# Layer-1 attention with V as the stationary operand in column quarters, exponentials normalised ahead of their transposes, and each activation cast placed behind its silu on ScalarE

## What was changed

Before, V was streamed against stationary exponentials, in two halves j of 128 queries (`b1_pv(b, j)`), and normalised afterwards. Now V is stationary, 32 columns for a pair of heads, and the eight products of a batch write the four 32-partition quarters of one PSUM bank, 256 queries each; the result is already transposed, so `b1_T2` and `b1_att` are gone. The denominators are summed by a new VectorE pair per unit (`b1_den`: sum and reciprocal) and multiplied in by a new GpSimd product per unit (`b1_norm`) before the transposes. The cast of each expert's activations goes from VectorE to ScalarE (`d1_high`). The orders of all four engine loops move with it: on TensorE the transposes of units 2 and 3 stand behind the first down product, the output projection earlier; TensorE's loop over full iterations is unrolled.

```diff
@@ -142,7 +142,7 @@
         NV, NK, NW = BATCH * PAIRS * 2 * VW, KC * BATCH * CTX, KC * D
         early = sb("early", [P, NV + NK + 2 * NW])
         v_blk = [early[:, 0:NV].rearrange("p (b r a v) -> p b r a v", b=BATCH, r=PAIRS, a=2),
-                 sb("v_blk1", [P, BATCH, PAIRS, 2, VW])[:]]
+                 sb("v_blk1", [P, BATCH, PAIRS, 2, DH])[:]]
         kT = [early[:, NV:NV + NK].rearrange("p (k c) -> p k c", k=KC), sb("kT1", [P, KC, BATCH * CTX])[:]]
         wk0, wv0 = (early[:, NV + NK + n * NW:NV + NK + n * NW + NW].rearrange("p (k d) -> p k d", k=KC)
                     for n in range(2))
...
@@ -576,19 +577,34 @@
                 pool.tensor_tensor(act1_low[e % 2][:].bitcast(F32R), act1[e % 2][:], act1_high[e % 2][:], ALU.subtract)\
                     .then_inc(S["act1l_set"], 1)
+            def b1_norm(b, u):
+                hold(pool, S["rden1_set"], 4 * b + u + 1)
+                s = soft[:, u, :].rearrange("p (h c) -> p h c", c=CTX)
+                pool.tensor_tensor(s, s, rden1[:, u, :, None].broadcast_to([P, 8, CTX]), ALU.mult)\
+                    .then_inc(S["norm_set"], 1)
             def layer1(b, stages=range(5)):
                 if 4 in stages:
                     d1_low(b - 4, 7)
+                if 2 in stages:
+                    b1_norm(b - 2, 0)
+                    b1_norm(b - 2, 1)
                 if 1 in stages:
                     a1_keys(b - 1)
+                if 2 in stages:
+                    b1_norm(b - 2, 2)
                 if 0 in stages:
                     a1_rstd(b)
-                if 3 in stages:
-                    for e in range(6):
+                if 2 in stages:
+                    b1_norm(b - 2, 3)
+                if 3 in stages:
+                    for e in range(5):
                         d1_low(b - 3, e)
                 if 2 in stages:
                     b1_rstd(b - 2)
                 if 3 in stages:
+                    d1_low(b - 3, 5)
                     d1_low(b - 3, 6)
             pool.wait_ge(S["kT_set"], 4)
@@ -774,13 +790,13 @@
             def b1_softT(b, u):
                 at_least(act, S["soft_T"], 4 * b + u + 1)
-                at_least(act, S["pv_mm"], ST * (BATCH + b))
+                at_least(act, S["pv_mm"], ST * BATCH + b)
                 act.activation(softT[:, u, :], banks[SOFT_BANK[u]][:, :], ACT.Copy).then_inc(S["softT_set"], 1)
             def b1_attT(b):
-                at_least(act, S["att_T"], BATCH + b + 1)
+                at_least(act, S["pv_mm"], ST * BATCH + b + 1)
                 at_least(act, S["o_mm"], BATCH + b)
-                act.activation(attT[:].rearrange("p k s -> p (k s)"), banks[0][:, :], ACT.Copy)\
+                act.activation(attT[:].rearrange("p k s -> p (k s)"), banks[4][:, :], ACT.Copy)\
                     .then_inc(S["attT_set"], 1)
             def c1_hT(b):
@@ -798,7 +814,14 @@
                 at_least(act, S["act1_set"], E1 * b + e - 1)
                 act.activation(silu1[e % 2][:], banks[5 + e % 2][:, 0:SEQ], ACT.Silu).then_inc(S["silu1_set"], 1)
+            def d1_high(b, e):
+                at_least(act, S["act1_set"], E1 * b + e + 1)
+                at_least(act, S["down1_mm"], E1 * b + e - 1)
+                act.activation(act1_high[e % 2][:].bitcast(F32R), act1[e % 2][:], ACT.Copy).then_inc(S["act1h_set"], 1)
             def layer1(b, stages=range(5)):
+                if 4 in stages:
+                    d1_high(b - 4, 7)
                 if 2 in stages:
                     b1_exp(b - 2, 0)
                     b1_exp(b - 2, 1)
@@ -814,21 +837,25 @@
                     b1_softT(b - 2, 1)
                 if 3 in stages:
                     d1_silu(b - 3, 0)
+                    d1_high(b - 3, 0)
                     d1_silu(b - 3, 1)
                 if 1 in stages:
                     a1_q(b - 1)
+                if 3 in stages:
+                    d1_high(b - 3, 1)
+                    d1_silu(b - 3, 2)
                 if 2 in stages:
                     b1_softT(b - 2, 2)
                     b1_softT(b - 2, 3)
                 if 3 in stages:
-                    for e in range(2, 5):
+                    d1_high(b - 3, 2)
+                    d1_silu(b - 3, 3)
+                if 2 in stages:
+                    b1_attT(b - 2)
+                if 3 in stages:
+                    for e in range(4, 8):
+                        d1_high(b - 3, e - 1)
                         d1_silu(b - 3, e)
-                if 2 in stages:
-                    b1_attT(b - 2)
-                if 3 in stages:
-                    d1_silu(b - 3, 5)
-                    d1_silu(b - 3, 6)
-                    d1_silu(b - 3, 7)
                 if 2 in stages:
                     c1_hT(b - 2)
...
@@ -1135,7 +1162,7 @@
             def b1_T(b, u):
-                at_least(pe, S["soft_set"], 4 * b + u + 1)
+                at_least(pe, S["norm_set"], 4 * b + u + 1)
                 if u == 0:
                     at_least(pe, S["logit1_set"], b)
                 else:
@@ -1146,26 +1173,20 @@
                     mm = pe.transpose(banks[SOFT_BANK[u]][:, P * r:P * r + P], soft[:, u, P * r:P * r + P], ident)
                 mm.then_inc(S["soft_T"], 1)
-            def b1_pv(b, j):
-                at_least(pe, S["softT_set"], 4 * b + 2 * j + 2)
-                at_least(pe, S["att_set"], ST * (BATCH + b) + j)
+            def b1_pv(b):
+                at_least(pe, S["softT_set"], 4 * b + 4)
+                at_least(pe, S["attT_set"], BATCH + b)
+                probs = softT.rearrange("p (j m) (g s) -> p m g j s", j=ST, g=4)
                 for r in range(PAIRS):
-                    mm = pe.matmul(banks[4][:, 2 * VW * r:2 * VW * r + 2 * VW],
-                                   softT[:, 2 * j + r // 4, P * (r % 4):P * (r % 4) + P],
-                                   v_blk[1][:, b, r].rearrange("p a d -> p (a d)"), start=True, stop=True)
+                    m, g = r // 4, r % 4
+                    mm = pe.matmul(banks[4][32 * g:32 * g + 32, SEQ * m:SEQ * m + SEQ],
+                                   v_blk[1][:, b, r].rearrange("p a d -> p (a d)"), probs[:, m, g], start=True, stop=True)
                 mm.then_inc(S["pv_mm"], 1)
-            def b1_T2(b):
-                at_least(pe, S["att_set"], ST * (BATCH + b) + ST)
-                if not (isinstance(b, int) and b == BATCH - 1):
-                    at_least(pe, S["q_set"], 2 * BATCH + b + 2)
-                for j in range(ST):
-                    for k in range(KC):
-                        mm = pe.transpose(banks[0][:, SEQ * k + P * j:SEQ * k + P * j + P], att[:, j, P * k:P * k + P], ident)
-                mm.then_inc(S["att_T"], 1)
             def b1_o(b):
                 at_least(pe, S["attT_set"], BATCH + b + 1)
+                if b < BATCH - 1:
+                    at_least(pe, S["q_set"], 2 * BATCH + b + 2)
                 for j in range(ST):
                     for k in range(KC):
                         mm = pe.matmul(banks[0][:, D * j:D * j + D], attT[:, k, P * j:P * j + P], wo1[:, k, :],
@@ -1232,28 +1253,26 @@
                     b1_T(b - 2, 1)
                 if 1 in stages:
                     a1_q(b - 1)
+                if 3 in stages:
+                    d1_down(b - 3, 0)
+                    d1_gu(b - 3, 2)
                 if 2 in stages:
                     b1_T(b - 2, 2)
                     b1_T(b - 2, 3)
-                    b1_pv(b - 2, 0)
-                if 3 in stages:
-                    d1_down(b - 3, 0)
-                    d1_gu(b - 3, 2)
+                if 3 in stages:
                     d1_down(b - 3, 1)
                     d1_gu(b - 3, 3)
                 if 2 in stages:
-                    b1_pv(b - 2, 1)
+                    b1_pv(b - 2)
                 if 3 in stages:
                     d1_down(b - 3, 2)
                     d1_gu(b - 3, 4)
                 if 2 in stages:
-                    b1_T2(b - 2)
+                    b1_o(b - 2)
                 if 3 in stages:
                     d1_down(b - 3, 3)
                     d1_gu(b - 3, 5)
                     d1_down(b - 3, 4)
-                if 2 in stages:
-                    b1_o(b - 2)
                 if 3 in stages:
                     d1_gu(b - 3, 6)
                     d1_down(b - 3, 5)
@@ -1273,7 +1292,7 @@
                 if b == 3:
                     pe.wait_ge(S["wparts_set"], 2)
                 layer1(b, range(b + 1))
-            with pe.Fori(5, BATCH) as b:
+            for b in range(5, BATCH):
                 layer1(b)
             for b in range(BATCH, BATCH + 4):
                 layer1(b, range(b - BATCH + 1, 5))
...
@@ -1649,15 +1667,14 @@
                 dve.tensor_tensor(soft[:, u, :].rearrange("p (h c) -> p h c", c=CTX), src,
                                   great[:, u, :, None].broadcast_to([P, 8, CTX]), ALU.subtract).then_inc(S["sub_set"], 1)
-            def b1_att(b, j):
-                at_least(dve, S["pv_mm"], ST * (BATCH + b) + j + 1)
```

(72 more changed lines are left out.)

## The computation

```python
# x: (8, 256, 256), ctx: (8, 64, 256); 16 query heads of 16, 4 key/value heads
x = x + _L1_xattn_ref(_layernorm(x), ctx, ctx, mask, Wq, Wk, Wv, Wo)
x = x + _L1_ffn_ref(_layernorm(x), router_gate, expert_gate_up, expert_down)
...
    scores = jnp.einsum('bqghd,bkgd->bghqk', Q, K) + m * rel   # 64 keys per head
    w = jax.nn.softmax(scores, axis=-1)
    out = jnp.einsum('bghqk,bkgd->bqghd', w, V)
    return out.reshape(b, q_len, 256) @ Wo
...
    # L1 experts: 8 experts, the best two weighted, silu(gate) * up, down
```

## Where the time went without the edit

| what | value |
|---|---|
| median of 3 runs | 728.97 us |
| profiled execution | 729.36 us, span 727.6 us, mean granted TensorE clock 0.799 |
| PE / PEld busy over the span | 590.6 us (81%) / 497.3 us (68%) |
| DVE / ACT / POOL busy over the span | 422.0 us (58%) / 180.6 us (25%) / 263.9 us (36%) |
| 561.00 to 595.70 us, one full iteration of layer 1 (34.70 us) | PE 33.92, PEld 29.21, DVE 26.98, ACT 12.35, POOL 9.71 us busy; granted clock 1.00 |
| POOL, 128x512 f32 elementwise (L562) | 1047 ns each |
| POOL, low part of an activation (L576) | 733 ns each |
| ACT silu of 128x256 (L799) | 383 ns each |

### One profiled run, no edit

One profiled execution on the slowest core, in us unless ns is written; L12 is line 12 of the kernel. 1 busy time (PEld: TensorE's weight loads), 2 busy tenths in 40 slices (PEclk: granted clock), 3 DMA queues, 4 the chain that ended last, 5 costly groups with the idle time before them and its releaser, 6 DMA issues.

```text
span 727.6 us, 11314 instructions
## 1 busy us (share of the span) xinstructions
PE 590.6 (81%) x3480; PEld 497.3 (68%) x3480; DVE 422.0 (58%) x1271; ACT 180.6 (25%) x391; POOL 263.9 (36%) x323
## 2 busy tenths in 40 slices
PE   6488899999996686747574076999999999999995
PEld 4377779888885574646463035697988888887985
DVE  2335767866775532212224563778787877868574
ACT  0212222232221112111121022415242424242330
POOL 4022312213222066777777452233222223222222
PEclk9765666566555588776887567899999999999998
DMA  6386110100011248575743341000000000000000
GB/s 182 93 283 204 34 33 0 33 32 14 17 32 32 70 134 215 133 194 135 198 74 51 69 132 58 1 2 15 1 15 2 14 0 14 1 15 16 1 15 15
DMA packets 34575, 46.93 MB, mean 65 GB/s; under 512 B 6830, under 2 KB 28342, under 8 KB 34534
## 3 DMA queue, kind: packets, MB, share of 16 engines
q1 hardware_dynamic: 24998, 35.47, 15.2%
q0 software_dynamic: 7680, 10.33, 8.2%
q10 hardware_dynamic: 1856, 0.63, 0.4%
HBM read 32.47 MB, written 13.92 MB: 64 GB/s over the span
## 4 chain that ended last, share of the span: by engine, by line
PE 32%; DMA 12%; issue 10%; POOL 6%; DVE 4%; ACT 1%; POOLq 1%; SPq 0%; DVEq 0%; ACTq 0%
PE bank L91 5%; PE bank L93 5%; PE bank L92 5%; DMA sum_scratch<-y_b,give 4%; PE bank L1131 4%; DMA sum_scratch<-y_a,give 4%; DMA sum_scratch<-x_all,give 3%; PE bank L1153 3%; PE bank L1171 2%; POOL act_low L576 2%; POOL sum_scratch L524 1%; DMA late<-sum_scratch 1%; PE bank L1133 1%; PE bank L1146 1%; POOL prob L510 1%
## 5 line engine op out<-in xcount | busy, mean ns | idle before, releaser
L576 POOL TENSOR_TENSOR act_low<-act,act_high 128x256 fp32r<-128x256 f32 x64 | 46.9, 733 | 112.5 <-DVE act_high L1740 112.5
L91 PE MATMUL bank<-hT,gu_all_cut 128*128 128x256 f32 x256 | 74.6, 291 | 0.0
L92 PE MATMUL bank<-hT_low,gu_all_cut 128*128 128x256 f32 x256 | 71.7, 280 | 0.0
L896 PEld LDWEIGHTS bank<-early,prob 128*128 128x128 f32 x256 | 55.4, 332 | 2.0 <-DVE prob L1343 2.0
L896 PE MATMUL bank<-early,prob 128*128 128x34 f32 (+1 forms) x256 | 55.3, 403 | 1.3 <-DVE prob L1343 1.3
L93 PE MATMUL bank<-hT,late_cut 128*128 128x256 f32 x192 | 53.6, 279 | 0.0
L799 ACT ACTIVATE silu<-bank 128x256 f32<-128x256 f32 x64 | 23.8, 383 | 115.4 <-PE bank L93 115.3
L1752 DVE SCALAR_TENSOR_TENSOR delta<-bank,share_c,delta 128x256 f32<-128x256 f32 x112 | 48.8, 476 | 1.7 <-PE bank L93 1.1
L91 PEld LDWEIGHTS bank<-hT,gu_all_cut 128*128 128x128 f32 x256 | 48.1, 188 | 2.0 <-issue 1.8
L92 PEld LDWEIGHTS bank<-hT_low,gu_all_cut 128*128 128x128 f32 x256 | 48.2, 188 | 0.2
L1736 DVE TENSOR_TENSOR act<-silu,bank 128x256 f32<-128x256 f32 x64 | 26.8, 419 | 35.0 <-ACT silu L799 34.4
(11 more groups left out here) (237 smaller groups left out, 1488.3 us busy)
## 6 DMA issues: line engine op xcount, KB each, us to landing
late<-in_gu SPq DMA_DIRECT2D x8, 768.0 KB, 4.8
late<-in_down SPq DMA_DIRECT2D x8, 384.0 KB, 4.9
x_all<-in_gu SPq DMA_DIRECT2D x4, 768.0 KB, 4.8
sum_scratch<-zrow SPq DMA_DIRECT2D x18, 128.0 KB, 2.3
x_all<-in_x SPq DMA_DIRECT2D x8, 256.0 KB, 2.7
gu_all<-in_gu SPq DMA_DIRECT2D x8, 256.0 KB, 7.7
sum_scratch<-x_all SPq DMA_DIRECT2D x8, 256.0 KB, 2.1
rows_scratch<-h_rows SPq DMA_DIRECT2D x8, 256.0 KB, 2.2
```

The costliest lines, as they stand in the source:

```text
L91: pe.matmul(out, left[0].bitcast(F32R), right[0].bitcast(F32R), start=start, stop=False)
L92: pe.matmul(out, left[0].bitcast(F32R), right[1].bitcast(F32R), start=False, stop=False)
L576: pool.tensor_tensor(act1_low[e % 2][:].bitcast(F32R), act1[e % 2][:], act1_high[e % 2][:], ALU.subtract)\
L896: mm = pe.matmul(banks[PV_BANK[j]][:, 2 * VW * r:2 * VW * r + 2 * VW], prob[:, r % 4, r // 4, P * j:P * j + P], v_blk[0][:, b, r].rearrang ...
```

## Measured

Run time went up by 5.6%.

The changed kernel took a median of 772.02 us (four runs, 771.24 to 775.94) beside 729.69 us before: 1.0555 times as long, 95% interval 1.0495 to 1.0616. It is slower, and above the forecast range of 735 to 765 us.

The account below looks back on a forecast made before the run. TensorE, busy 33.92 of 34.70 us per iteration, counts unless something arrives later; a later first down product and the work behind it add 2.7 to 5.2 us, 15 to 33 over seven batches: 747 us, 80% range 735 to 765.

Parts of the forecast that it names:

- about 3.1 us later: First activation product on VectorE: delayed about 3.1 us per iteration, and the first down product, which needs it, too.
- TensorE would idle ahead of the first down product: TensorE before the first down product: idles some 5 us, its former filling work now standing behind that product.
- if the quarters overlap: New value product on TensorE: 0.9 us if the four column quarters overlap fully; -0.4 us behind the down product.
- VectorE's small router steps: VectorE ahead of the first activation product: the prediction names no added time for these steps.
- the idle time was taken to cost only itself: TensorE's gap of some 5 us: the prediction names no further cost of idling, such as a lower clock.
- four sums and reciprocals of 0.95 us each: VectorE ahead of the first activation product: each estimated 0.95 us with hand-over, 3.8 us in all.
- nearly solid with 0.69 us idle: VectorE from first maximum to first activation product before the change: 11.95 us with only 0.69 us idle.
- the two transposes and the value product: TensorE: they used to fill the wait ahead of the first down product and now stand behind it.
- no overlap: New value product on TensorE: 3.4 us one after the other; +2.1 us behind the first down product.
- The casts: Casts leaving VectorE: with the earlier output projection, may give back 0.5 us or so.
- The first attention iteration: Iteration without experts: gains a few us from the shorter tail.

## Review

### Why the prediction was wrong

The prediction said slower, 747 us with a range of 735 to 765, because the first activation product of an iteration would come about 3.1 us later and TensorE would idle ahead of the first down product. Direction and place were right. The size was not: 772.02 us, 1.0555 times the time before.

The main cause: TensorE stands idle for 6.48 us in a full iteration ahead of the first expert's down product, and runs at half clock after it. An iteration grew from 34.77 to 41.28 us, seven times, which is the whole loss. Several lists of work end almost together ahead of that gap, and nothing is left on TensorE to fill it.

Of the 6.51 us, 4.69 lie ahead of the first down product, where 3.1 were forecast, and 1.82 behind it, where -0.4 was forecast if the quarters overlap, as they did. Two terms of the sum failed: VectorE's small router steps were taken at their old price, and the idle time was taken to cost only itself. Beside them, the path was wrong: VectorE's list is not the only one that sets the first activation product.

- **The sums on VectorE.** The prediction priced the delay as four sums and reciprocals of 0.95 us each. Each cost about 0.9 us, so this term was sized well. Of the 11.95 us from the first maximum to the activation product, which it called nearly solid with 0.69 us idle, VectorE was busy for 9.64; now the stretch takes 16.51 us, 14.41 of them busy, so the gaps between its steps took up almost nothing of the new work. The sums are not the cause alone: with them left out the kernel still took 770.28 us (1.0534).
- **The hold-up in small steps beside GpSimd.** The prediction took VectorE's five router steps at their old price. From the first to the last they now take 3.4 us instead of 1.8. A product of 128x2 elements, 0.16 us in all iterations before, took 0.97 us beside GpSimd's second normalising product; two of 128x16 took 1.07 us together instead of 0.26 and one more 0.81 instead of 0.18, beside two GpSimd products that the kernel before had too. The prediction had no term for these 1.5 us, about the difference between 3.1 and 4.6. They are read from the traces; no run took them away alone, and with all normalising left out the five steps still took 2.6 us.
- **The chain that was missed.** The change also moves the router's weights ahead of the fourth maximum. The fourth exponential, two copies, a table load of 1.28 us and the first silu stand behind that maximum in ScalarE's fixed order, and in the changed kernel VectorE waits 0.41 us for that silu after its own list is done. So with the sums out the product could come only 1.24 us earlier (17.27 us after the iteration's first score product instead of 18.51; 13.94 before the change). With the fourth maximum alone put back ahead, the median was 770.12 us (ratio 1.0459, 1.0360 to 1.0559), and the product came at 17.26. With both it came at 14.48, and the kernel took 747.98 us (1.0236, 1.0158 to 1.0315).
- **Why each removal alone gave little.** Each brought the first down product 1.24 or 1.08 us earlier, and the rest of the iteration then took 1.08 or 1.05 us longer, because the clock stayed at half for some 5.6 us behind the gap instead of 3.2. So the other list took most of each gain, and the clock nearly all of what was left; both together gave some 24 us.
- **TensorE's own order.** It was said that the two transposes and the value product which had filled this wait now stand behind the down product. This held: with both chains away, putting the two transposes ahead of it again took 747.98 us to 738.33 us (1.0089).
- **Behind the down product.** Full overlap of the quarters was to give -0.4 us there, no overlap +2.1; measured +1.82 us (20.78 against 18.96). That this lies between the two is luck, since the value product is 1.00 us, as the overlapping case had it. What failed is that the idle time was taken to cost only itself: the granted clock was 0.50 for 3.2 us behind the gap, and 18 products took 3.7 us instead of 2.2. With the gap filled by 13 idle products the clock stayed at 1.00, the iteration became 1.49 us shorter and the kernel 9.4 us (762.59 us; ratio 1.0448 instead of 1.0555), though it did more work. That is the larger part of the 2.2 us between forecast and measurement; a wait of 1.24 us later in the iteration, 0.64 us before, is most of the rest.
- **The casts.** They were thought nearly neutral, and were: with them back on VectorE the kernel took 774.26 us (1.0593, 1.0529 to 1.0657).
- **The first attention iteration.** It was to gain a few us. Layer 1 reached the transposes that close it 4.64 us earlier; what made this was not taken apart.
- **What stays open.** The last 0.9% above the time before, with sums out and both orders back, were not taken apart by a run. The traces show candidates: the fourth normalising product standing behind the layer-norm's step on GpSimd, and, in the changed kernel, a low part that TensorE awaits for 1.24 us late in the iteration. The 0.9% also hide something: six iterations of that kernel took 36.3 us each on average instead of 34.5, and it got to layer 1's first closing transposes 5.6 us earlier. The unrolled loop of TensorE and the earlier output projection were not tried alone.

### What to carry to other kernels

Before pricing an added step by the engine that runs it, follow every input of the instruction that the busiest engine waits for: lists that end within half a microsecond hide each other, and taking away one leaves the others. Read the granted clock too before calling a removal useless: here the down product came 1.24 us earlier and the clock took 1.08 us back. Look at what the busiest engine does while it waits; moving its filler behind the wait costs twice, by the gap and by the clock after it. A product that becomes three times faster (3.42 to 1.00 us here) is worth nothing when the time it frees only widens such a gap.

### What the runs showed of the hardware

- Products in f32 into the four 32-partition quarters of one bank overlap: eight of 256 columns, 16 records of 0.379 us, end within 1.00 us, where one after the other they would need 3.4 us at the rate of the 512-column products.
- TensorE's granted clock was 0.50 of full speed (1.2 GHz) after it had idled for 6.48 us in an iteration, and 1.00 when the gap held products. A removal that shortens the gap can be lost again in the clock: with the sums out the gap was 5.62 us, the first down product came 1.24 us earlier, and the rest of the iteration took 1.08 us longer, with the clock at 0.50 and 0.51 for 5.65 us behind the gap instead of 0.50 for 3.2.
- VectorE's smallest products with both inputs in SBUF were held by GpSimd's work. In the timeline of VectorE before the change the same step was

```profile
571.83 0.16 DVE L1706 TENSOR_TENSOR wpair<-wpair,egap 128x2 f32<-128x2 f32 x1
```

  and 0.97 us at 587.59 us after it, while GpSimd was in its second normalising product (1.04 us from 587.50). The Trainium skill, page "SBUF — State Buffer", section "Who interferes with whom", says that a VectorE instruction with two SBUF inputs contends with a GpSimd instruction that reads SBUF; this trace agrees with these numbers. An earlier router step with one input, a tensor_scalar of 128x2, shows the same: before the change it took 0.84 us beside two GpSimd products (569.52 to 571.57 us), and in the changed kernel, with GpSimd idle, 0.12 us.
